# Attention with fp16 parts in its query, key and value projections, and another order inside its step

### Which function is being tuned?

```python
x = x + attn(_layernorm(x))          # 1 x 2048 x 256, 16 heads of 128
def attn(x):
    q = x @ (wq_codes * repeat(wq_scales, 32)) + bq     # k and v likewise
    scores = einsum('bqhd,bkhd->bhqk', q, k) / sqrt(128)
    out = einsum('bhqk,bkhd->bqhd', softmax(scores), v)
    return out @ (wo_codes * repeat(wo_scales, 32)) + bo
x = x + moe(_layernorm(x)); x = x + linear_attn(_layernorm(x)); x = x + moe(_layernorm(x))
```

### What does the change do?

The normalized inputs of attention and the query, key and value weights become fp16 parts, in places of attention's own; the fp32r parts for the later stages are allocated after attention. Within a step the second half of tile 2 is scored before the first outputs; ScalarE makes tile 2's exponentials before the high part of the next queries; VectorE takes both maxima of tile 2, then adds both pieces of the outputs, then takes the queries' low part.

```diff
+    def make_parts(self, nc, ctx):
+        self.xh, self.xl = [ctx.enter_context(nc.sbuf_tensor(name, [P, KC, TOK], F32R)) for name in ("normed_hi", "normed_lo")]
...
-        Wh = [sb(f"wqkv_hi{i}", [P, 3, KC, HD], F32R) for i in range(2)]
-        Wl = [sb(f"wqkv_lo{i}", [P, 3, KC, HD], F32R) for i in range(2)]
+        Wh = [sb(f"wqkv_hi{i}", [P, 3, KC, HD], FP16) for i in range(2)]
+        Wl = [sb(f"wqkv_lo{i}", [P, 3, KC, HD], FP16) for i in range(2)]
+        xh, xl = sb("normed_hi", [P, KC, TOK], FP16), sb("normed_lo", [P, KC, TOK], FP16)
...
-                    for k, (w, x) in enumerate(((Wh, S.xh), (Wh, S.xl), (Wl, S.xh))):
+                    for k, (w, x) in enumerate(((Wh, xh), (Wh, xl), (Wl, xh))):
...     # TensorE
                 score(n, 2, 0, hh, qq)
+                score(n, 2, 1, hh, qq)
                 if has_rest:
                     pe.wait_ge(o_lo, n - 1)
                     if b == 2:
                         pe.wait_ge(wo_split, pair * 2 + (hh + 1))
                     outputs(obank, 0, h2, ya_made)
-                score(n, 2, 1, hh, qq)
...     # ScalarE
+                exponentials(n, 2, qq)
                 if not (last and b == NB - 1):
                     queries_hi(hq, qn, n + 2)
-                exponentials(n, 2, qq)
                 exps_hi(n, 2)
...     # VectorE
                 maximum(n, 2, 0)
+                maximum(n, 2, 1)
+                negate(n, 2)
                 if has_rest:
                     add_first(n, b2)
-                maximum(n, 2, 1)
-                negate(n, 2)
+                    add_second(n, b2)
                 if not (last and b == NB - 1):
                     queries_lo(hq, qn, n + 2)
-                if has_rest:
-                    add_second(n, b2)
```

More of the change, by code:

```diff
@@ L56, in __init__ @@
         self.x = sb("residual", [P, NT, DM], FP32)
-        self.xh = sb("normed_hi", [P, KC, TOK], F32R)
-        self.xl = sb("normed_lo", [P, KC, TOK], F32R)
         self.ident = sb("identity_sb", [P, P], FP32)
+    def make_parts(self, nc, ctx):
+        self.xh, self.xl = [ctx.enter_context(nc.sbuf_tensor(name, [P, KC, TOK], F32R)) for name in ("normed_hi", "normed_lo")]
     def sem(self, name):
@@ L81, with __init__ @@
 class Norm:
-    def __init__(self, nc, S, ctx, name, places, xn, banks, loads=None):
+    def __init__(self, nc, S, ctx, name, places, xn, banks, loads=None, parts=None):
         sb = lambda n, shape, dt: ctx.enter_context(nc.sbuf_tensor(f"{places}_{n}", shape, dt))
@@ L100, in __init__ @@
         turned = banks
+        xh, xl = parts or (S.xh, S.xl)
+        read = (lambda part: part) if parts else fp
         stats_done, var_ready, sd_ready = sem("stats_done"), sem("var_ready"), sem("sd_ready")
@@ L157, in lows @@
                     dve.wait_ge(hi_ready, n + 1)
-                    dve.tensor_tensor(S.xl[:, c, block_of(b)], turned[n % 4],
-                                      fp(S.xh[:, c, block_of(b)]), ALU.subtract).then_inc(lo_ready, 1)
+                    dve.tensor_tensor(xl[:, c, block_of(b)], turned[n % 4],
+                                      read(xh[:, c, block_of(b)]), ALU.subtract).then_inc(lo_ready, 1)
             statistics(0)
@@ L201, in highs @@
                     act.wait_ge(turned_ready, n + 1)
-                    act.activation(S.xh[:, c, block_of(b)], turned[n % 4], ACT.Copy).then_inc(hi_ready, 1)
+                    act.activation(xh[:, c, block_of(b)], turned[n % 4], ACT.Copy).then_inc(hi_ready, 1)
             for h in range(2):
@@ L299, in attention_stage @@
         four = [front[0][:, 0:TB], front[0][:, TB:HALF], front[1][:, 0:TB], front[1][:, TB:HALF]]
-        norm = Norm(nc, S, ctx, "n1", "n1", both[:, :].rearrange("p (t d) -> p t d", d=DM), four, x_loaded)
+        norm = Norm(nc, S, ctx, "n1", "n1", both[:, :].rearrange("p (t d) -> p t d", d=DM), four, x_loaded, (xh, xl))
         block = ctx.enter_context(nc.Block())
@@ L403, in split_qkv @@
                 pool.wait_ge(wqkv_step, h + 1)
-                pool.tensor_tensor(flat(Wl[i]), codes[:, 0:NW], fp(flat(Wh[i])), ALU.subtract).then_inc(w_split, 1)
+                pool.tensor_tensor(flat(Wl[i]), codes[:, 0:NW], flat(Wh[i]), ALU.subtract).then_inc(w_split, 1)
             def split_o(h, i):
@@ L1937, in hybrid_block @@
         attention_stage(nc, S, a["x"], a["identity"], a["wqkv_codes"], a["wqkv_scales"], a["wo_codes"], a["wo_scales"], a["bo"])
+        S.make_parts(nc, ctx)
         for i in range(2):
```

### Where does the old version spend its time?

The page is one execution under the profiler, slowest core; times in us unless marked ns, Lnnn a source line. Parts: engine busy times, 40 slices in busy tenths (PEclk is TensorE's granted clock), DMA queues, the critical chain, the costliest instruction groups (busy, mean ns, idle before and its releaser), DMA issues. The chain is left out here.

```text
span 2951.3 us, 39331 instructions
## 1 busy us (share of the span) xinstructions
PE 2753.4 (93%) x14112; PEld 1808.8 (61%) x14112; DVE 2039.7 (69%) x2696; ACT 1630.8 (55%) x2193; POOL 1228.6 (42%) x918
## 2 busy tenths in 40 slices
PE   5999999999999999999999999899999786899999
PEld 3455555555554554555555554589888675688888
DVE  6667666676666766666676676797566566996665
ACT  5666676666766666767676667432232334432222
POOL 2433424334333433433334323267555243376554
PEclk9999999999999999999999999999999886999999
DMA  4889898898988888888888889243332101152332
GB/s 120 149 158 158 157 170 143 159 169 141 173 162 143 167 160 153 162 159 152 158 163 152 150 156 163 54 117 82 91 85 73 43 15 43 57 131 77 83 82 79
DMA packets 1099053, 369.74 MB, mean 125 GB/s; under 512 B 1069552, under 2 KB 1081200, under 8 KB 1092848
## 3 DMA queue, kind: packets, MB, share of 16 engines
q1 hardware_dynamic: 1098864, 367.34, 63.8%
HBM read 94.11 MB, written 4.72 MB: 33 GB/s over the span
## 5 line engine op out<-in xcount | busy, mean ns | idle before, releaser
L417 POOL TENSOR_TENSOR a_exponentials_lo<-a_exponentials,a_exponentials_hi 128x1024 f16<-128x1024 f32 x128 | 273.5, 2137 | 1146.0 <-ACT a_exponentials_hi L638 1146.0
L638 ACT ACTIVATE a_exponentials_hi<-a_exponentials 128x2048 f16<-128x2048 f32 x256 | 488.8, 1909 | 9.6 <-ACT a_exponentials L628 2.3
L716 DVE TENSOR_REDUCE a_halfmax<-a_scores_front 128x1 f32<-128x1024 f32 x256 | 312.8, 1222 | 206.6 <-PE a_scores_front L465 189.5
L628 ACT ACTIVATE a_exponentials<-a_scores_front,a_negmax 128x1024 f32<-128x1024 f32 x256 | 284.4, 1111 | 209.2 <-DVE a_negmax L721 209.2
L716 DVE TENSOR_REDUCE a_halfmax<-a_scores_back 128x1 f32<-128x1024 f32 x256 | 313.5, 1225 | 109.4 <-PE a_scores_back L465 101.0
L473 PE MATMUL a_out<-a_turned_hi,a_values_hi 128*128 128x512 f16 x1008 | 383.3, 380 | 0.0
L473 PE MATMUL a_out<-a_turned_hi,a_values_lo 128*128 128x512 f16 x1008 | 382.0, 379 | 0.0
L1054 POOL TENSOR_TENSOR mr_e_inner_lo<-mr_e_inner,mr_e_inner_hi 128x512 fp32r<-128x512 f32 x160 | 219.4, 1372 | 236.4 <-ACT mr_e_inner_hi L1284 236.4
L1114 PE MATMUL mr_banks<-normed_hi,mr_e_w_hi 128*128 128x512 f32 x768 | 303.8, 396 | 1.4 <-ACT mr_weights_by_expert L1273 1.4
L1114 PE MATMUL mr_banks<-normed_lo,mr_e_w_hi 128*128 128x512 f32 x768 | 302.2, 393 | 0.0
L1114 PE MATMUL mr_banks<-normed_hi,mr_e_w_lo 128*128 128x512 f32 x768 | 300.3, 391 | 0.0
(11 more groups left out here) (291 smaller groups left out, 6101.5 us busy)
## 6 DMA issues: line engine op xcount, KB each, us to landing
mr_weights_by_feature<-weights_by_expert SPq DMA_DIRECT2D x30, 768.0 KB, 6.9
mr_e_raw<-in_experts_w SPq DMA_DIRECT2D x48, 384.0 KB, 3.3
mr_weights_by_feature<-weights_by_expert SPq DMA_DIRECT2D x28, 512.0 KB, 7.5
mr_weights_by_feature<-weights_by_expert SPq DMA_DIRECT2D x38, 256.0 KB, 5.0
a_codes<-in_wqkv_codes SPq DMA_DIRECT2D x16, 385.5 KB, 4.5
a_scales<-in_wqkv_scales SPq DMA_DIRECT2D x16, 384.0 KB, 4.5
a_turned_hi<-a_exponentials_hi SPq DMA_TRANSPOSE x256, 4.6
a_turned_lo<-a_exponentials_lo SPq DMA_TRANSPOSE x256, 5.0
```

The lines of the kernel that those rows point to most:

```text
L417: pool.tensor_tensor(El[t][:, 0:HALF], E[t][:, 0:HALF], Eh[t][:, 0:HALF], ALU.subtract)
L628: act.activation(E[t % 2][:, keys], half_of(t, half), ACT.Exp, bias=negmax[:, t:t + 1], scale=SCALE, accum_out=rowsum[qq][:, t, half:half ...
L638: act.activation(Eh[t % 2][:, :], E[t % 2][:, :], ACT.Copy).then_inc(e_hi, 1)
L716: dve.tensor_reduce(halfmax[:, t, half:half + 1], half_of(t, half), AX.X, ALU.max).then_inc(half_ready, 1)
```

### How fast was the old version?

| what | value |
|---|---|
| median of three runs | 2950.73 us (2949.68 to 2952.52) |
| the profiled execution: its time, its span | 2953.23 us, 2951.3 us |
| attention's share of the span | about 0 to 1850 us |
| one attention step, from the half scored at 626.20 to the one at 654.50 us | 28.3 us |
| busy from 600 to 900 us: TensorE, VectorE, ScalarE, GpSimd | 288.6, 208.1, 206.1, 105.5 us of 300 |
| the same stretch: granted TensorE clock, DMA share | 1.00, 0.89 |
| DMA share from 900 to 1200 us | 0.87 |
| TensorE waiting for the exponentials before a back half, 60 to 1860 us | 70.7 us in 65 waits |

### What did the forecast say?

The prediction took TensorE to bound attention, 64 steps of 28.3 us. Saving 1.55 us in about 63 steps gives 97 us, less 7 us for returning waits: 2950.7 - 90 = 2861 us, range 2842 to 2900 us.

### What happened to the run time?

Run time went down by 2.5%.

| what | before | after |
|---|---|---|
| median | 2951.62 us (4 runs, 2949.68 to 2952.83) | 2878.94 us (4 runs, 2871.77 to 2879.35) |
| ratio, 95% interval | | 0.9749 (0.9732 to 0.9766) |
| the profiled execution: its time, its span | 2953.23, 2951.3 us | 2879.03, 2877.2 us |
| start of attention's last matmul | 1867.03 us | 1792.17 us |
| one attention step | 28.30 us | 27.09 us |

The kernel became 72.7 us faster, where the forecast said 90 us. Attention ends 74.9 us earlier, and from there to the end both traces take about 1085 us (2951.3 - 1867.0 = 1084.3, 2877.2 - 1792.2 = 1085.0). So the whole gain lies in attention's steps.

A forecast was written before the change was run, and what follows sets the result against it.

The forecast's parts named there:

- two short waits in a step: TensorE's only gaps in an attention step: 0.27 us before the first outputs, 1.1 us before the last tile's second score half.
- both waits: Moving the second score half ahead of the outputs fills 0.27 us; exponentials ahead of the queries remove the 1.1 us wait.
- near 622.3 us: Start of ScalarE's tile 2 exponentials in the step, forecast to move there from 623.85 once their maximum is queued directly.
- the queries' place behind the exponentials: Strongest way to end slower: late queries hold up key projection and last maximum, transposes late; 2985 us, slower 0.06.
- The 0.09 us for each of the three fp16 projections: Attention's fp16 projections, three a step, shrink from 1.60 to 1.51 us each.
- The 0.1 us for the second outputs entering fp32r from fp16: Estimated cost per attention step, on TensorE, of the second outputs following an fp16 projection.
- 1.1 + 0.27 + 0.27 - 0.1 = 1.55 us: Saving per attention step: exponentials' wait, first outputs' wait and three shorter projections, less the second outputs' fp16 entry.
- The 7 us taken off for margins: Deduction from the 97 us attention gain for waits of the tight margins that come back.

### Why the forecast held, and which step of it failed

The main cause of the 72.7 us is that ScalarE makes the exponentials of the third tile (tile 2) before the high part of the next queries. TensorE scores the second half of the last tile into a bank that these exponentials must have emptied. In the old order they stood behind the query projection, and TensorE waited 1.1 us for them in each step; now it does not wait there. With everything changed but ScalarE's part the kernel took 2910.97 us (one run), and with it 2878.94, so this part gives 32.0 us, or 0.53 us a step. It is less than 1.1 us because a new wait of TensorE takes the other half back. Each of the other parts gives less: with the fp16 parts alone the kernel took 2934.85 us against 2951.86 before, 17.0 us, and adding TensorE's and VectorE's order to that brought 2910.97 us, 23.9 us, because the first outputs no longer wait. With the new order alone, in fp32r, it took 2891.63 us, 60.2 us less than before.

Point by point:

- That TensorE bounds the stage, with two short waits in a step, held. Its busy time rose from 288.6 to 294.6 of 300 us. The DMA share rose with it, from 0.89 to 0.92, and TensorE waits for no transpose in the steady steps.
- That both waits would go (1.1 us before the last back half, 0.27 us before the first outputs) held. The exponentials started where they were forecast: near 622.3 us in the old step's time. In the trace after, all of the step lies 0.51 us later (tile 2's first score at 618.49 instead of 617.98), and they start at 622.79. The queries' low part ends at 626.45, and the key projection, which needs it, starts at 627.02 behind its scores with no hole. So the queries' place behind the exponentials made TensorE wait for nothing.
- The 0.09 us for each of the three fp16 projections held: with the fp16 parts alone the step went from 28.30 to 28.00 us, 0.1 for each. The trace shows a weight load of the projections at 189 ns in fp32r and 98 ns in fp16, and starts of matmuls of 512 columns 0.23 and 0.216 us apart. The Trainium skill (TensorE: Matmul & The Clock Gate, section "Weight-path perf modes — Fast Weight Load (FWL) and DoubleRow") says that the fast weight load applies to full 128-column weights that are not fp32; the trace agrees for fp16, and shows the fp32r loads at about twice the time.
- The 0.1 us for the second outputs entering fp32r from fp16, "as the first ones did", was a misreading. With the fp16 parts alone they take 0.72 us behind an fp16 projection, and before the change 0.71 behind an fp32r one, so the entry costs 0.01 us at most. The first outputs, at 0.83 us (619.55 to 620.38), were slower because they started after a wait.
- The step that failed is the sum behind these, "1.1 + 0.27 + 0.27 - 0.1 = 1.55 us" (its terms add up to 1.54): it has no term for the second outputs waiting for the first piece of the residual sums. The change moved that piece on VectorE behind the second maximum and the negation. TensorE, which now goes through the first outputs and the query projection at once, is back at the same bank before the piece has been added. The hole is 0.49 us by the starts, and with the slower start behind a wait it costs 0.59. With that piece cut to 4 of 256 columns the step fell from 27.09 to 26.59 us and the time by 30.5 us, to 2848.41 us.
- The 7 us taken off for margins stood for other waits, the queries' and the back bank's, which did not come back in the steady steps. That is in part luck: the missed wait holds TensorE up just before the last tile's scores, and so gives the exponentials time. They end at 625.09 and TensorE needs the bank at 625.72. With the first piece cut short they end at 616.86 and the bank is wanted at 616.96, and TensorE waited for them 11 times instead of twice.
- Per step the forecast said 1.55 us and 1.21 was measured. With nearly all of the missed wait taken away it was 28.30 - 26.59 = 1.71, so the other terms together were about 0.16 us too small. Of this 0.11 is at the first outputs: the stretch from the end of the scores to the next fp16 matmul went from 1.10 to 0.72 us, which is 0.38 instead of 0.27, as they no longer start after a wait. The rest is about what the fp32r entry was over-charged and what the fp16 parts gave beyond 0.27. That these errors, about 10 us in 63 steps, ran against the missed wait and brought the result nearer to the forecast is luck.

Whether another order of VectorE's work keeps the gain without the new wait is open: the edit above made the piece shorter and did not move it. With the piece ahead of the second maximum, its 0.87 us would come before the maximum for which ScalarE's exponentials wait.

### What carries over to other kernels?

When an order is changed on one engine, go through every wait on whatever moved back in it, not only the wait that the move is meant to shorten. Here the maxima moved ahead of the residual sum, and the next matmul group into that bank was one projection of 1.3 us away. And when the change shortens the work between a release and its next use, the saving there is lost for as long as the release decides: the fp16 parts took 0.30 us off a step in the old order and 0.20 in the new one. A wait that looks smaller after a change may only have moved: measure the whole stretch around it, from start to start.

### What did the runs show of the hardware?

A printed wait of TensorE can be much shorter than what it costs. The row of the new wait sums to 21.8 us over 62 steps, 0.35 each, and taking it away made the step 0.50 us shorter; the old wait is printed as 0.95 us and is 1.1 by the starts. The printed matmul of 512 columns lasts 379 ns, while in a run they start 216 ns apart. So the printed end lies 0.16 us behind the moment when the next one could have started, and this much of each hole is not printed. The Trainium skill (Perfetto Trace Analysis, section "Per-instruction lifecycle: what the profiler-reported window actually captures") says that a TensorE instruction's end is estimated from its size; these numbers agree.

Starting after a wait costs something too. Six fp32r matmuls of 256 columns take 0.71 us behind running fp32r matmuls and 0.72 us behind running fp16 ones, counted from the slot where the next matmul would have started. Behind a wait, counted from their own start, they take 0.82 us: the second starts 0.22 us after the first (623.60 to 623.82), where before the change it followed after 0.11 us (623.07 to 623.18).
